# A recommender's MLP: user rows transposed unpadded, first inputs rounded ahead of w2, early softmax sums on GpSimd, second group's gathers after w2

**Trace summary.** One profiled execution on the slowest core, in us unless ns is written; L12 is line 12 of the kernel. 1 busy time (PEld: TensorE's weight loads), 2 busy tenths in 40 slices (PEclk: granted clock), 3 DMA queues, 4 the chain that ended last, 5 costly groups with the idle time before them and its releaser, 6 DMA issues.

```text
span 92.6 us, 1469 instructions
## 1 busy us (share of the span) xinstructions
PE 85.0 (92%) x490; PEld 70.4 (76%) x491; DVE 67.7 (73%) x185; ACT 49.4 (53%) x156; POOL 39.1 (42%) x44
## 2 busy tenths in 40 slices
PE   4989958999999999999999999999999999999900
PEld 1347636887998988898889888988898889888800
DVE  1449647999988998396739773977399985298971
ACT  5235497538589654674367436843684252940110
POOL 6475008778778777877778000000019520100000
PEclk9999999999999999999999999999999999999997
DMA  0999799999999999310100000000000000000000
GB/s 4 317 300 223 207 341 330 401 283 260 170 173 158 71 32 44 13 8 1 1 1 1 0 0 0 7 0 0 0 0 0 0 0 0 0 7 0 0 4 7
DMA packets 5289, 7.79 MB, mean 84 GB/s; under 512 B 1621, under 2 KB 2081, under 8 KB 5282
## 3 DMA queue, kind: packets, MB, share of 16 engines
q1 hardware_dynamic: 4258, 7.16, 22.7%
q0 software_dynamic: 1024, 0.54, 16.9%
HBM read 7.68 MB, written 0.02 MB: 83 GB/s over the span
## 4 chain that ended last, share of the span: by engine, by line
PE 68%; DVE 11%; DMA 7%; ACT 4%; SPq 4%; issue 3%; ACTq 0%; DVEq 0%
PE ps_l L772 12%; PE ps_l L775 12%; PE ps_l L774 12%; DMA w_raw<-w 7%; PE ps_xa L710 5%; PE ps_h L733 4%; DVE dot_sink L548 4%; PE ps_h L726 3%; PE ps_h L737 3%; PE ps_h L734 3%; PE ps_h L727 3%; DVE h_lo L530 2%; PE ps_fm L759 2%; PE ps_xa L718 2%; DVE dot_sink L688 2%
## 5 line engine op out<-in xcount | busy, mean ns | idle before, releaser
L548 DVE SCALAR_TENSOR_TENSOR dot_sink<-ps_l,out_b 128x512 f32<-128x512 f32 x24 | 15.6, 687 | 10.1 <-PE ps_l L775 10.1
L772 PE MATMUL ps_l<-w_hi,h_hi 128*128 128x512 f32 x56 | 22.2, 396 | 0.0
L775 PE MATMUL ps_l<-w_hi,h_lo 128*128 128x512 f32 x56 | 22.1, 395 | 0.0
L774 PE MATMUL ps_l<-w_lo,h_hi 128*128 128x512 f32 x56 | 22.1, 395 | 0.0
L285 POOL DMA_INDIRECT user_rows<-user_emb,emb_idx x16 | 17.1, 1069 | 11.0 <-DMA w_raw<-w 5.4
L300 POOL DMA_INDIRECT fm_rows<-fm_user,fm_idx x16 | 15.9, 992 | 4.9 <-issue 4.6
L775 PEld LDWEIGHTS ps_l<-w_hi,h_lo 128*128 128x128 f32 x56 | 10.5, 188 | 2.6
L774 PEld LDWEIGHTS ps_l<-w_lo,h_hi 128*128 128x128 f32 x56 | 10.5, 188 | 2.0
L772 PEld LDWEIGHTS ps_l<-w_hi,h_hi 128*128 128x128 f32 x56 | 10.5, 188 | 2.0
L530 DVE SCALAR_TENSOR_TENSOR h_lo<-ps_h,h_hi 128x512 fp32r<-128x512 f32 x16 | 10.4, 681 | 1.2 <-ACT h_hi L379 1.2
L347 ACT ACTIVATE xa_hi<-ps_xa 64x256 fp32r<-64x256 f32 x7 | 2.7, 381 | 15.6 <-PE ps_xa L710 15.5
(11 more groups left out here) (121 smaller groups left out, 172.2 us busy)
## 6 DMA issues: line engine op xcount, KB each, us to landing
vis_in<-visual SPq DMA_DIRECT2D x8, 256.0 KB, 9.3
lookup_in<-lookup_inputs SPq DMA_DIRECT2D x8, 256.0 KB, 9.6
w_raw<-w SPq DMA_DIRECT2D x4, 256.0 KB, 7.2
out_b<-out_rows SPq DMA_DIRECT2D x1, 768.0 KB, 8.6
fold_w_sb<-fold_w SPq DMA_DIRECT2D x1, 512.0 KB, 3.4
user_rows<-user_emb,emb_idx POOLq DMA_INDIRECT x16, 9.8
w_raw<-hidden_w SPq DMA_DIRECT2D x1, 256.0 KB, 5.4
fm_rows<-fm_user,fm_idx POOLq DMA_INDIRECT x16
```

The lines of the kernel that those rows point to most:

```text
L548: last = nc.vector.scalar_tensor_tensor(out=dot_sink[:, tile % 4, j, :], in0=rows, scalar=0.0, in1=w3_b[:, j, :], op0=ALU.max, op1=ALU.mul ...
L772: nc.tensor.matmul(o, hi, r(w2_hi[:, k, :]), start=(k == 0 and tile < ADDED_TILES), stop=False, skip_group_check=True)
L774: nc.tensor.matmul(o, hi, r(w2_lo[:, k, :]), start=False, stop=False, skip_group_check=True)
L775: last = nc.tensor.matmul(o, r(h_lo[:, parity, k, tc]), r(w2_hi[:, k, :]), start=False, stop=(k == KT - 1), skip_group_check=True)
```

**Starting point.**

| what | us |
|---|---|
| median of 3 runs (lowest, highest) | 94.8 (94.36, 95.14) |
| profiled execution, its own time | 94.4 |
| its span in the trace | 92.6 |
| TensorE busy | 85.0 (92%) |
| VectorE busy | 67.7 (73%) |
| ScalarE busy | 49.4 (53%) |
| GpSimd busy | 39.1 (42%) |
| chain that ended last: TensorE's share | 68% |
| TensorE's wait for the padded copy | 0.9 |

**Computes.**

```python
user = user_emb[user_id]
hr = hour_emb[hour]
face = jnp.stack([gender_emb[gender], attr_emb[attribute], age_emb[age]], axis=1)
face = scale[:, None, :] * jnp.tanh(face)
embeddings = jnp.concatenate([user[:, None, :], hr[:, None, :], face], axis=1)
...
vis = visual @ visu_w.T + visu_b
x = jnp.concatenate([embeddings.reshape(B, 5 * FACE_K), vis], axis=1)
x = jax.nn.relu(x @ w1.T + b1)
x = jax.nn.relu(x @ w2.T + b2)
x = x @ w3.T + b3
return jax.nn.softmax(fm + x, axis=1)
```

**Change tried.** The user rows are transposed straight out of the gathered tile into the lower half of the projection's PSUM bank, after the projection; users and visual part change places in that bank and in w1's rows. So one ScalarE and one VectorE instruction round both parts, and the padded tile, its memset and its eight copies go. In the first group this rounding stands ahead of the first w2 chunk's, and the two halves of layer 1 are rounded between the w2 chunks. GpSimd issues the gathers of tiles 0 and 1, waits for w2, and issues the other fourteen. The early softmax's add, subtract, sum and product move to GpSimd; VectorE keeps the maximum and the reciprocal, and the softmax of tile 14 ends after the last dot products.

```diff
             pool.wait_ge(emb_idx_ready, 1)
-            gather_users(0, 4)
+            gather_users(0, 2)
             pool.wait_ge(w2_in[KT - 1], 16)
-            gather_users(4, TILES)
+            gather_users(2, TILES)
...
+            pool.wait_ge(dots_done, ALONE)
+            pool.wait_ge(base_done, 1)
+            nc.gpsimd.tensor_tensor(out=logits[:], in0=mlp[:, 0:ALONE, :], in1=base[:, 0:ALONE, :],
+                                    op=ALU.add).then_inc(early_logits, 1)
+            pool.wait_ge(early_top, 1)
+            nc.gpsimd.tensor_tensor(out=shifted[:], in0=logits[:], in1=both(top[:]),
+                                    op=ALU.subtract).then_inc(logits_shifted, 1)
+            pool.wait_ge(exp_done, 1)
+            nc.gpsimd.tensor_tensor(out=denom[:, 0:ALONE], in0=expd[:, 0:ALONE, 0], in1=expd[:, 0:ALONE, 1],
+                                    op=ALU.add).then_inc(early_sums, 1)
+            pool.wait_ge(early_inv, 1)
+            nc.gpsimd.tensor_tensor(out=probs[:, 0:ALONE, :], in0=expd[:, 0:ALONE, :], in1=both(inv[:, 0:ALONE]),
+                                    op=ALU.mult).then_inc(probs_done, 1)
...
+            def inputs_hi(g, parity):
+                act.wait_ge(xa_ready, g + 1)
+                nc.scalar.activation(r(xa_hi[:, parity, :]), ps_xa[:, 0:GROUP], ACT.Identity,
+                                     bias=visb).then_inc(xa_hi_done, 1)
...
-            vis_inputs_hi(0, 0)
             act.wait_ge(w1_in, 16)
             nc.scalar.activation(r(w1_hi[:]), w1_raw[:], ACT.Copy).then_inc(w1_hi_done, 1)
+            inputs_hi(0, 0)
             w2_split(0)
-            act.wait_ge(pad_zeroed, 1)
-            pad_copy(0, 0)
+            hidden_hi(0, 0, 0)
             w2_split(1)
-            user_inputs_hi(0, 0)
+            hidden_hi(0, 0, 1)
             w2_split(2)
-            hidden_hi(0, 0, 0)
-            hidden_hi(0, 0, 1)
             w2_split(3)
...
             plain_hot(0, 0)
+            inputs_lo(0, 0)
             w2_rest(0)
-            user_inputs_lo(0, 0, 2)
+            hidden_lo(0, 0, 0)
             w2_rest(1)
-            hidden_lo(0, 0, 0)
             hidden_lo(0, 0, 1)
...
             output_dots(ALONE)
+            dve.wait_ge(early_logits, 1)
+            nc.vector.tensor_tensor(top[:], logits[:, :, 0], logits[:, :, 1], ALU.max).then_inc(early_top, 1)
...
                 if half:
+                    dve.wait_ge(early_sums, 1)
+                    nc.vector.reciprocal(inv[:, 0:ALONE], denom[:, 0:ALONE]).then_inc(early_inv, 1)
...
-                if not half:
-                    alone_probs(0)
             dve.wait_ge(half_done, 2)
             alone_shift(1, last_base[:])
+            alone_probs(0)
             alone_probs(1)
...
+            def transpose_users(g):
+
+                pe.wait_ge(user_in[g], 16 * TILES_PER_GROUP)
                 for t in range(TILES_PER_GROUP):
-                    last = nc.tensor.transpose(user_bank(g)[:, t * P:(t + 1) * P], user_pad[:, parity, t, :],
-                                               ident[:])
-                if g == 0:
-                    last.then_inc(transposed, 1)
+                    last = nc.tensor.matmul(ps_xa[0:EMB, t * P:(t + 1) * P],
+                                            user_rows[:, g * TILES_PER_GROUP + t, :], ident[:],
+                                            start=True, stop=True, is_transpose=True)
+                last.then_inc(xa_ready, 1)
...
             first_layer2()
-            transpose_users(1, 1)
             project(1, 1)
+            transpose_users(1)
             layer2(0, 0, 1)
```

More of the change, by code:

```diff
@@ L101, in rec_program @@
         fm_rows = sb("fm_rows", [P, TILES, 2])
-        user_pad = sb("user_pad", [P, 2, TILES_PER_GROUP, P])
         scale_signed = sb("scale_signed", [P, 2, GROUP])
@@ L168, in rec_program @@
         act_step = sem("act_step")
-        pad_zeroed = sem("pad_zeroed")
         visw_zeroed = sem("visw_zeroed")
@@ L187, in rec_program @@
         dots_done = sem("dots_done")
-        pad_ready = sem("pad_ready")
         scale_rounded = sem("scale_rounded")
@@ L196, in rec_program @@
         vis_lo_done = sem("vis_lo_done")
-        projected = sem("projected")
-        transposed = sem("transposed")
+        xa_ready = sem("xa_ready")
         xa_hi_done = sem("xa_hi_done")
@@ L216, in rec_program @@
         exp_done = sem("exp_done")
+        early_logits = sem("early_logits")
+        early_top = sem("early_top")
+        early_sums = sem("early_sums")
+        early_inv = sem("early_inv")
         alone_low = sem("alone_low")
@@ L228, in scales @@
             return lookup_in[:, g, 1, :].bitcast(fp32)
[L230 to L235, removed]
         def fold_bank(half):
@@ L290, in _ @@
             nc.gpsimd.memset(fold_bias[:], 0.0).then_inc(bias_zeroed, 1)
-            nc.gpsimd.memset(visw_hi[:, :, EMB:P], 0.0)
-            nc.gpsimd.memset(visw_lo[:, :, EMB:P], 0.0).then_inc(visw_zeroed, 1)
-            nc.gpsimd.memset(user_pad[:], 0.0).then_inc(pad_zeroed, 1)
+            nc.gpsimd.memset(visw_hi[:, :, 0:EMB], 0.0)
+            nc.gpsimd.memset(visw_lo[:, :, 0:EMB], 0.0).then_inc(visw_zeroed, 1)
             pool.wait_ge(emb_idx_ready, 1)
-            gather_users(0, 4)
+            gather_users(0, 2)
             pool.wait_ge(w2_in[KT - 1], 16)
-            gather_users(4, TILES)
+            gather_users(2, TILES)
             pool.wait_ge(fm_idx_ready, 1)
@@ L316, in _ @@
                                         in1=user_rows[:, tiles(g), :], op=ALU.add).then_inc(totals_ready, 1)
+            both = lambda x: x.rearrange("p (t a) -> p t a", a=1).to_broadcast([P, ALONE, 2])
+            pool.wait_ge(dots_done, ALONE)
[11 more added lines that the diff above has]
+                                    op=ALU.mult).then_inc(probs_done, 1)
         @block.scalar
@@ L326, in round_scale @@
                                      scale=sign_of).then_inc(scale_rounded, 1)
[L328 to L331, removed]
             def visual_hi(g, parity):
@@ L402, in _ @@
             act.wait_ge(visw_in_done, 16)
-            nc.scalar.activation(r(visw_hi[:, :, 0:EMB]), visw, ACT.Copy).then_inc(visw_hi_done, 1)
+            nc.scalar.activation(r(visw_hi[:, :, EMB:P]), visw, ACT.Copy).then_inc(visw_hi_done, 1)
             visual_hi(0, 0)
@@ L407, in _ @@
             fold_half_hi(1)
-            vis_inputs_hi(0, 0)
             act.wait_ge(w1_in, 16)
             nc.scalar.activation(r(w1_hi[:]), w1_raw[:], ACT.Copy).then_inc(w1_hi_done, 1)
+            inputs_hi(0, 0)
             w2_split(0)
-            act.wait_ge(pad_zeroed, 1)
-            pad_copy(0, 0)
+            hidden_hi(0, 0, 0)
             w2_split(1)
-            user_inputs_hi(0, 0)
+            hidden_hi(0, 0, 1)
             w2_split(2)
-            hidden_hi(0, 0, 0)
-            hidden_hi(0, 0, 1)
             w2_split(3)
             visual_hi(1, 1)
-            pad_copy(1, 1)
             round_scale(1, 1)
-            user_inputs_hi(1, 1)
-            vis_inputs_hi(1, 1)
+            inputs_hi(1, 1)
             act.wait_ge(tab_in, 16)
@@ L435, in _ @@
             visual_hi(2, 0)
-            pad_copy(2, 0)
             act.wait_ge(out_rows_in, 16)
@@ L448, in _ @@
                 parity = g % 2
-                user_inputs_hi(g + 1, 1 - parity)
-                vis_inputs_hi(g + 1, 1 - parity)
+                inputs_hi(g + 1, 1 - parity)
                 seed(2 * g + 3)
@@ L454, in _ @@
                 fm_scale(g, parity)
-                pad_copy(g + 2, parity)
                 seed(2 * g + 4)
@@ L459, in _ @@
                 user_norms(g)
-            user_inputs_hi(GROUPS - 1, 1)
-            vis_inputs_hi(GROUPS - 1, 1)
+            inputs_hi(GROUPS - 1, 1)
             seed(TILES - 1)
@@ L515, in visual_lo, with inputs_lo @@
                                         ALU.subtract).then_inc(vis_lo_done, 1)
[L517 to L526, removed]
+            def inputs_lo(g, parity):
+                dve.wait_ge(xa_hi_done, g + 1)
+                nc.vector.scalar_tensor_tensor(out=r(xa_lo[:, parity, :]), in0=ps_xa[:, 0:GROUP], scalar=visb,
+                                               in1=xa_hi[:, parity, :], op0=ALU.add,
+                                               op1=ALU.subtract).then_inc(xa_lo_done, 1)
             def hidden_lo(g, parity, j):
@@ L578, in _ @@
             dve.wait_ge(visw_hi_done, 1)
-            nc.vector.tensor_tensor(r(visw_lo[:, :, 0:EMB]), visw, visw_hi[:, :, 0:EMB],
+            nc.vector.tensor_tensor(r(visw_lo[:, :, EMB:P]), visw, visw_hi[:, :, EMB:P],
                                     ALU.subtract).then_inc(visw_lo_done, 1)
@@ L585, in _ @@
             fold_half_lo(1)
-            vis_inputs_lo(0, 0, 1)
             dve.wait_ge(w1_hi_done, 1)
@@ L601, in _ @@
             output_dots(0)
-            user_inputs_lo(1, 1, 3)
-            vis_inputs_lo(1, 1, 4)
+            inputs_lo(1, 1)
             dve.wait_ge(tab_hi_done, 1)
```

(38 more changed lines are left out.)

**Forecast.** The prediction took TensorE, working almost without a gap from the first layer-2 matmuls to the tail, to set the time. It summed 94.8 + 2.6 (stall) - 0.7 (tail) = 96.7 and forecast 96.6 us, range 94.9 to 98.6.

**Outcome.** Change in run time: +0.69%.

The changed kernel takes 95.57 us (median of 20 runs, 94.51 to 97.51), the kernel before 94.99 us beside it (20 runs, 93.94 to 96.77): a ratio of 1.0069, 95% interval 1.0041 to 1.0096. It is slower by 0.7%, clear of the noise, but by only a third of the 1.8 us that were forecast. Medians here are of all runs; ratios leave the disturbed, slower runs of either kernel out.

The account below looks back on a forecast made before the run.

Parts of the forecast that it names:

- the 1.8 us that were forecast: Whole kernel: forecast to slow from 94.8 us to 96.6 us.
- The forecast direction, slower: Whole kernel: slower by over 1% given a chance of 0.73, within 1% 0.17, faster by over 1% 0.10.
- The stall: TensorE at the second group's transposes: waits for held gathers, so layer 2 starts at 22.3 us, 2.6 later than before.
- w2 was to land 0.5 us earlier: Loads at the start: with two gathers fewer ahead of it, w2 lands perhaps 0.5 us earlier.
- The landing after issue: Second gather after w2: rows usable about 6.9 us after issue, as for tile 5 before; they land at about 22.1.
- The 2.6 us: Second tile's layer 2: starts 2.6 us later, added in full to the 94.8 us of the kernel before.
- The tail: Kernel's end: early softmax on GpSimd mostly leaves the path ahead of tile 14's dot products, credited with 0.7 us.
- The start: First user transposes: no wait for ScalarE's padded copy, first chain about 0.9 us earlier if gathered tiles land by 11.66.
- The sum: Whole kernel: 94.8 + 2.6 - 0.7 = 96.7 us, forecast as 96.6.
- The way to the faster side: Second group's gathers land by 18.8 us, no stall, both gains stand: 93.2 us; faster by over 1% has chance 0.10.
- a slower TensorE after the stall: TensorE after a stall of some 3 us: possible slowdown, shown by no row, left to the top of the range.

**Why the prediction was right in direction and wrong in size.**

- **The main cause: the held gathers.** With the gathers of tiles 2 and 3 put back ahead of w2, the changed kernel took 94.09 us instead of 95.57, a ratio to the kernel before of 0.990 instead of 1.007. The hold costs about 1.6 us (1.0069 / 0.990; by the two intervals an estimate of 1.1 to 2.1); without it the change would be a gain of 1%. The forecast said that TensorE would stand at the second group's transposes until these rows land, and pay for it in full. That held: it stood there for 1.85 us, from 19.50 to 21.35, the second tile's layer 2 started 1.81 us later than before, and the last matmul still ended 1.66 us later. The forecast direction, slower, was right.

- **The stall was sized 0.8 us too large.** This is the step that failed. Against the kernel before, the second tile's layer 2 was forecast 2.6 us later, and is 1.81 us later in the trace (21.52 for 19.71). Three parts of this term missed. w2 was to land 0.5 us earlier with two gathers fewer ahead of it, an estimate that no row gave; it did not (GpSimd starts behind it at 14.04, before at 14.03), which by itself would have made the stall longer. The landing after issue was taken from one gather, 6.9 us, where the shortest of the sixteen in that trace was 5.6; it took 6.02, and 5.3 and 5.7 in two other kernels with the hold. And the second gather was issued at 15.29 instead of 15.70, since the first one took 0.95 us instead of 1.37. The misses of 0.5 one way and of 0.9 and 0.4 the other partly cancel, which is luck.

- **The stall was added to the wrong base.** A second step failed with it. The 2.6 us were counted from the trace of an execution that took 94.4 us, and added to the median of 94.8. That execution was a quick one: its span is 92.6 us, while 30 later runs of the same kernel have median spans of 93.1 and 93.0. So a typical run of the kernel before had some 0.4 us less to lose than the trace said, an estimate from these spans; that the difference lies at the start is not shown.

- **A gather's landing belongs to the traffic around it.** With the visual and lookup loads of groups 2 to 7 held back until the second group's user rows were in, the second of its two gathers landed in 3.33 us instead of 6.02, and the stall was gone. The kernel took 97.59 us even so: those loads came late, TensorE waited 2.02 us for the work behind them, and at the lower clock after that wait seven matmuls took some 1.7 us more. The Trainium skill, "Trainium Kernel Development and Optimization", section "Key Constraints", says that DMAs issued from the SP, ACT and POOL queues run on the same 16 DMA engines and interleave; this pair of traces agrees: the gathers come from GpSimd's queue, the held loads from SyncE's. The Trainium skill, "DMA: Bandwidth & Descriptors", section "Anatomy of one DMA — SWDGE (gpsimd) path", fits the time of one DMA issued by GpSimd as about 2.0 us plus the bytes at 436 GB/s, an estimate of 2.1 us for 32 KB. No gather of the user's rows was that quick here: the shortest of any trace took 3.3 us, and the measurement decides.

- **The tail: right.** The early softmax's sums on GpSimd were credited with 0.7 us. From TensorE's last matmul to the last probabilities it takes 2.15 us instead of 2.96, a gain of 0.81. With the softmax put back on VectorE the kernel took 96.45 us, 0.88 more than the changed one, and its trace has 3.00 us there. The interval of that run is wide (a ratio of 1.0008 to 1.0304), but all seven traces agree: 2.96 to 3.00 us in the four kernels with the early softmax on VectorE, 2.15 us in the three with its sums on GpSimd. VectorE now waits for TensorE there instead of the other way round.

- **The start: less than was credited, but it didn't enter the sum.** The unpadded transposes and the earlier rounding were to move the first chain up by 0.9 us. Alone they make a ratio of 0.9995 (0.9944 to 1.0046), so at most about 0.5 us of the whole time. In the one trace of that kernel the first transposes are 0.82 us earlier and the second tile's layer 2 is 0.55 us earlier. Some 0.3 us of this are lost outside the span, where all 51 runs of kernels with the new transposes spend 1.98 to 2.21 us and all 35 with the padded copy 1.75 to 1.85; the cause of that stays open, and the forecast had nothing for it. With the hold in place the gain at the start is covered, because the stall ends when the rows land, whenever TensorE gets there.

- **The sum.** In the trace the last matmul ends 1.66 us later and the tail is 0.81 us shorter; 0.85 are left, and the spans differ by 0.9 (93.5 for 92.6). With what lies outside the span the two profiled executions differ by 1.26 us (95.66 for 94.4). The medians differ by 0.58 us, and by the ratio 0.66, because the profiled execution of the kernel before was quicker than its median (94.4 for 94.99), and that of the changed kernel was not (95.66 for 95.57). Why the old kernel's runs swing so is argued, not shown: the stall absorbs a late start, and the old kernel has no such slack. In the run with the softmax back on VectorE, which has the stall, the first layer-2 matmul came at 15.92, half a microsecond later than the changed kernel's 15.42, and the second tile's layer 2 only 0.14 us later (21.66 for 21.52).

- **The way to the faster side** was that the gathers of tiles 2 and 3 would land by 18.8 us with fewer transfers around them, and the stall vanish. They did land at 18.63 when the later loads were held, so the mechanism exists; with the loads issued as in this kernel they landed at 21.31. The forecast also left room for a slower TensorE after the stall; its granted clock stayed at 1.00.

**What to carry to other kernels.**

Before a small gather is moved behind large loads, look for the instruction that needs it first, and read its landing from several gathers in the same traffic: an engine that works in fixed order pays for a late one almost in full (1.66 of 1.81 us here). A copy that waits for data in another engine's queue also holds up what stands behind it there: the same hold took 2.9 us by the medians with the padded copy and 1.6 us without, though the intervals overlap. A difference read from one trace is added to the time of that execution, not to the median of others. Small operations of a tail are worth moving to an idle engine when they stand ahead of a busy engine's last long ones (0.8 us here).

**What the runs showed of the hardware that was not expected.**

- The time from issue to landing of one 128-row gather (32 KB) went from 6.02 to 3.33 us when the loads queued beside it were held back and nothing else was changed.
- Two gathers fewer ahead of w2 (two of 128 rows each instead of four) did not let the four w2 chunks land clearly sooner. GpSimd's wait for them ended at 13.86 to 14.26 us in four traces with two gathers ahead, at 14.03 and 14.23 in two with four, and at 15.74 in a third with four, whose first lookup inputs came late.
- A wait of 1.85 us left TensorE's granted clock at 1.00 in the stretches around it. After a wait of 2.02 us in the run with the later loads held, the clock stood at 0.62 and 0.53 of full speed in the next two stretches of 2 us. In stretches of half a microsecond it is 0.50, the lower of its two levels (1.2 of 2.4 GHz), from 28.5 to 31.5 us; TensorE had been busy from 22 to 26.66 us and idle from there until the clock fell. Layer-2 matmuls in that run's chain took 0.43 us each where they take 0.23 to 0.24 at full clock:

```profile
29.48 0.43 PE ps_l L741
29.91 0.43 PE ps_l L742
...
32.03 0.23 PE ps_l L741
```

- The start swings with when the first lookup inputs land by more than the whole change moves it. In one execution of the changed kernel with four gathers ahead of w2, ScalarE got these inputs at 9.30 us, and layer 2 of the second tile began at 22.12. In the trace of the kernel that differs from it only in having the early softmax on VectorE, ScalarE started on them at 7.2 us, and that layer 2 began at 19.16.
